# A fused attention and FFN kernel: order of the sync engine's transfers at the start of attention

**Trace summary.** One profiled execution on the slowest core, in us unless ns is written; L12 is line 12 of the kernel. 1 busy time (PEld: TensorE's weight loads), 2 busy tenths in 40 slices (PEclk: granted clock), 3 DMA queues, 4 the chain that ended last, 5 costly groups with the idle time before them and its releaser, 6 DMA issues.

```text
span 1240.0 us, 22071 instructions
## 1 busy us (share of the span) xinstructions
PE 1219.2 (98%) x8074; PEld 856.6 (69%) x8074; DVE 815.8 (66%) x1927; ACT 608.6 (49%) x954; POOL 382.9 (31%) x567
## 2 busy tenths in 40 slices
PE   9999999999999989999999999999989999999999
PEld 7988888888888866444444444444436999888997
DVE  6665665665565488899998989899943444444442
ACT  6455352625253332667666766667666223332222
POOL 3243332423231423232222222233223223332223
PEclk9999999999999999999999999999999999999999
DMA  8020120202020474856665555563021121111100
GB/s 306 1 85 32 55 64 23 65 21 86 1 85 6 109 154 71 134 103 98 99 104 105 87 89 89 97 104 71 23 63 47 46 54 35 47 40 38 49 18 17
DMA packets 85940, 87.45 MB, mean 71 GB/s; under 512 B 16444, under 2 KB 68668, under 8 KB 85564
## 3 DMA queue, kind: packets, MB, share of 16 engines
q1 hardware_dynamic: 85736, 86.02, 32.0%
q10 hardware_dynamic: 96, 0.01, 0.0%
HBM read 51.75 MB, written 33.84 MB: 69 GB/s over the span
## 4 chain that ended last, share of the span: by engine, by line
PE 92%; DVE 2%; ACT 2%; issue 2%; POOL 1%; DMA 1%; SPq 0%; ACTq 0%; POOLq 0%; DVEq 0%
PE big L547 29%; PE bank L576 15%; PE bank L547 12%; PE bank L1851 12%; PE bank L1817 11%; PE big L1836 11%; PE bank L507 1%; PE bank L1814 1%; ACT PT L1253 1%; PE bank L1859 0%; DVE part_mx L1518 0%; DVE X L1434 0%; SPq L801 0%; DVE xn L497 0%; PE big L528 0%
## 5 line engine op out<-in xcount | busy, mean ns | idle before, releaser
L1253 ACT ACTIVATE PT<-big 128x1024 f32<-128x1024 f32 (+3 forms) x384 | 296.5, 810 | 135.9 <-PE big L1836 134.5
L1518 DVE TENSOR_REDUCE part_mx<-bank 128x1 f32<-128x512 f32 (+2 forms) x518 | 328.6, 685 | 37.3 <-PE bank L1817 36.4
L612 ACT ACTIVATE silu<-big 128x512 f32<-128x512 f32 x127 | 75.9, 598 | 270.4 <-PE big L547 252.6
L1817 PE MATMUL bank<-K,Q 96*128 96x128 bf16 (+2 forms) x1280 | 197.1, 262 | 2.0 <-DVE part_mx L1518 1.0
L1836 PE MATMUL big<-Q,K 99*128 99x512 bf16 (+3 forms) x768 | 187.5, 327 | 6.6 <-ACT PT L1253 4.8
L1043 POOL TENSOR_SCALAR_AFFINE_SELECT PT<-PT 128x256 f32<-128x256 f32 x256 | 103.2, 406 | 291.1 <-ACT PT L1253 287.7
L1817 PEld LDWEIGHTS bank<-K,Q 96*128 96x128 bf16 x1280 | 96.6, 97 | 113.6 <-DVE part_mx L1518 53.0
L1851 PE MATMUL bank<-PT,Vg 128*32 128x512 f32 (+3 forms) x1536 | 163.6, 498 | 0.5 <-POOL PT L1043 0.2
L576 PE MATMUL bank<-wd_h,gT_h 128*128 128x256 f32 x512 | 147.2, 287 | 0.4 <-POOL gT_l L699 0.4
L576 PE MATMUL bank<-wd_h,gT_l 128*128 128x256 f32 x512 | 144.2, 282 | 0.0
L576 PE MATMUL bank<-wd_l,gT_h 128*128 128x256 f32 x512 | 144.1, 281 | 0.0
(11 more groups left out here) (243 smaller groups left out, 2144.8 us busy)
## 6 DMA issues: line engine op xcount, KB each, us to landing
Q<-q_parts SPq DMA_DIRECT2D x192, 64.0 KB, 4.8
K<-k_parts SPq DMA_DIRECT2D x96, 128.0 KB, 5.1
v_groups<-va SPq DMA_DIRECT2D x32, 256.0 KB, 2.4
Vg<-v_groups SPq DMA_DIRECT2D x16, 512.0 KB, 7.7
o_groups<-Osb SPq DMA_DIRECT2D x32, 256.0 KB, 2.4
o_in<-o_groups SPq DMA_DIRECT2D x128, 32.0 KB, 1.8
o_in<-o_sums SPq DMA_DIRECT2D x128, 32.0 KB, 1.8
X<-in_x SPq DMA_DIRECT2D x7, 512.0 KB, 9.8
```

What stands on the lines that cost most here:

```text
L612: act.activation(silu[:, j % 2, :], up_bank(f, c, j)[0], ACT.Silu).then_inc(f.silu_done.sem, 1)
L1253: act.activation(PT[:, h0:h0 + 2, 0:w], st[:, :, 0:w], ACT.Exp, scale=SCALE).then_inc(p_done.sem, 1)
L1518: dve.tensor_reduce(part_mx[:, g % 2, col:col + (nh - 1) * CT + 1:CT, slot], s, AX.X, ALU.max).then_inc(ring_free.sem, 1)
L1817: last = pe.matmul(s[:, j * nk * P:(j + 1) * nk * P], Q[g][0:PARTS, qt // CT, h0 + j, qt % CT * P:(qt % CT + 1) * P], K[g][0:PARTS, h0 + j ...
```

**Timings so far.**

| | us |
|---|---|
| profiled execution, its own time | 1241.75 |
| its span in the trace | 1240.0 |
| TensorE (PE) busy | 1219.2 (98%) |
| VectorE (DVE) busy | 815.8 (66%) |
| ScalarE (ACT) busy | 608.6 (49%) |
| GpSimd (POOL) busy | 382.9 (31%) |
| PE busy in 488 to 496 us | 5.79 of 8.00 |
| PE busy in 508 to 516 us | 8.00 of 8.00 |
| PE busy in 516 to 524 us | 6.31 of 8.00 |
| VectorE busy in 508 to 516 us | 7.40 of 8.00 |
| sync engine issues the load of group 2 | from 488.24 |
| sync engine issues the load of group 3 | 498.31 to 507.8 |
| last part of group 1's first row maxima on GpSimd | 500.61, 0.42 long |

**Task.**

```python
x = x + 0.5 * ffn(layernorm(x))
x = x + attn(layernorm(x))      # 16 heads of 16 channels
x = x + 0.5 * ffn(layernorm(x))

def attn(x):
    q, k, v = x @ w_q.T, x @ w_k.T, x @ w_v.T
    mem_out = retrieve(q, memories, memory_norms)   # 4 memories, softmax weighted
    scores = einsum('bhqd,bhkd->bhqk', qh, kh) * 16 ** -0.5
    local = softmax(where(causal, scores, -1e9)) @ vh
    return (sigmoid(gate) * mem_out + (1 - sigmoid(gate)) * local) @ w_o.T
```

**Patch.** The semaphore of a slot's loads counts the 18 transfers of Q and K; the transfer of V has a semaphore of its own, which pv waits on at a group's first step. The sync engine sends the second half of group 0's row maxima (ScalarE did so before), ahead of the load of group 2. In the first turn it sends the first half of group 1's row maxima ahead of the load of group 3, and not behind it. GpSimd does its part of the row maxima at memory tile t ahead of that tile's sum, and not behind it.

```diff
-        stack_in = [Tally(sem(f"stack_in{g}"), 0, 16 * 19) for g in range(GROUPS)]
+        stack_in = [Tally(sem(f"stack_in{g}"), 0, 16 * 18) for g in range(GROUPS)]
+        v_in = [Tally(sem(f"v_in{g}"), 0, 16) for g in range(GROUPS)]
...
-                sp.dma_start(Vg[g][:, :, :], v_dram[b, g, :, :, :]).then_inc(done, 16)
+                sp.dma_start(Vg[g][:, :, :], v_dram[b, g, :, :, :]).then_inc(v_in[g].sem, 16)
...
                     if G:
                         store_o(G - 1, 1)
+                    if first(G):
+                        max_rows(sp, *after_groups(b, g, 1), 0)
                     if not (last and g > 0):
                         if not first(G):
                             sp.wait_ge(pv_done.sem, pv_done.after(G * NQ - 1))
                         load(*after_groups(b, g, 3))
-                    if not (last and g == GROUPS - 1):
+                    if not first(G) and not (last and g == GROUPS - 1):
                         max_rows(sp, *after_groups(b, g, 1), 0)
...
             max_rows(sp, 0, 0, 0)
+            max_rows(sp, 0, 0, 1)
             sp.wait_ge(am_ready.sem, am_ready.after(2 * B * BT - 1))
             load(0, 2)
...
             for t in range(BT):
+                start(beside_half(t, 0))
                 memory_sum(t)
-                start(beside_half(t, 0))
                 start(beside_half(t, 1))
...
-            max_rows(act, 0, 0, 1)
             act.wait_ge(sum_done.sem, sum_done.after(BT - 1))
             exps(0, 0, 0)
             exps(0, 0, 1)
...
                 G = b * GROUPS + g
+                if i == 0:
+                    pe.wait_ge(v_in[g].sem, v_in[g].after(b))
                 if i in FIRST_QUAD:
                     pe.wait_ge(o_out.sem, o_out.after(2 * G + qc - 1))
```

**After the run.** The edit hardly moved the run time (-0.24%).

The kernel after the change took 1239.07 us (median of 22 runs, 1237.02 to 1242.5) against 1242.53 us before (22 runs, 1239.94 to 1243.68). The ratio is 0.9976, with a 95% interval of 0.9971 to 0.9982: faster by about 3.0 us (0.0024 x 1242.53; the two medians lie 3.46 apart).

What follows compares the result with a forecast made beforehand. The prediction took TensorE, busy 98% of the span, to bound the kernel. Gains of 1.05 + 1.69 + 0.3 = 3.0 us, with VectorE perhaps taking some tenths back, gave 1239.1 us, 2.9 less; range 1237.8 to 1240.8 us.

Steps and rivals of the forecast that it cites:

- The stand for group 1's rows: At the start of group 1: TensorE's wait until 520.26 us for late row maxima goes, 1.69 us gained.
- The sum of three terms: Around 440 to 520 us: gains at the first exponential, group 1's start and V's wait add to 3.0 us.
- the first two terms: In group 0: V's wait before the first score, counted as 0.3 us, and the earlier first exponential, 1.05 us.
- the third: At the start of group 1: the wait for its first row maxima goes, 1.69 us gained.
- The first exponential: At the start of group 0: without the row-maxima issue on ScalarE, it and TensorE start about 1.05 us sooner.
- V's 0.9 us: Before group 0's first score: the wait for V goes, but later stages wait for ScalarE and VectorE; about 0.3 us counted.
- Later loads: Loads of groups 2 and 3 start about 2 and 4 us later, but are needed later still.
- The slower way out: Waits of about 3 us each at group 2's first scores and group 1's second-half rows: about 1245 us, chance 0.04.
- VectorE take anything back: In the stretch where VectorE is busy 7.40 of 8.00 us, it may take back some tenths of the gain.

**Why the time came out as foretold, and which steps were not right.**

The prediction was 1239.1 us, 2.9 less than the 1242.0 measured till then, and the kernel after takes 1239.07 us, with a ratio of 0.9976 (0.9971 to 0.9982). **The main cause of the gain is two parts together: the first row maxima of group 1 sent ahead of the load of group 3, and GpSimd's part of group 0's second row maxima made ahead of the memory tile's sum.** The first moved the landing of these rows from 520.1 to 508.2 us and took away TensorE's stand of 1.69 us there; the second shortened its stand for the first exponential from 1.69 to 0.77 us. With these two parts (the second with the sync engine sending), and V's wait as before, the kernel took 1239.72 us, and executions with a mean granted clock of 0.997 or less were 1 of 11, where they were 56 of 67 before. With the early rows alone it took 1242.42 us (ratio 1.0), with the second part alone 1246.61, with all of the change but the early rows 1245.33, with all but the second part 1242.45.

- **The stand for group 1's rows, 1.69 us.** This step was right in mechanism and size. The rows now land at 508.2 us, 9.8 us before they are needed, and in every trace with early rows TensorE gained 1.7 us there.
- **The sum of three terms.** For the whole change the terms do add up while the clock holds: in the trace TensorE gained 1.0 us at the first score, 0.92 at the first exponential and 1.73 at group 1, 3.65 in all, and executions with a mean clock of 1.000 took 1237.67 us (5 of 22) against 1241.19 before (9 of 67), 3.5 less. What the sum does not say is that the first two terms hang on the third. While the rows go behind the load, their landing sets when group 1 starts: with the other parts in place and the rows late, TensorE came 2.29 us ahead, stood 4.44 us until the landing at 520.7, and its granted clock fell to half inside that stand; it left 2.39 us behind. That is why taking the early rows out of the change cost 6.3 us (1239.07 to 1245.33; 5.6 by the ratios) and not 1.7.
- **The first exponential, 1.05 us "with the issue gone from ScalarE".** The stand fell from 1.69 to 0.77 us, so the size was about right (0.92). The issue need not go for that: with ScalarE issuing the transfers as before, but GpSimd's parts made early, the stand was 0.77 us as well. ScalarE had waited for parts that GpSimd made at 490.68, behind the last sum, over 2 us after the first issue. Whether moving the issue alone would have done it too was not run. The time with ScalarE issuing was 1240.04 us, 1.0 over the change, but its clock was at 0.997 or less in 7 of 10 executions; at like clock the two agree within 0.6 us.
- **The granted clock, which the prediction left out.** In the trace of the early rows alone the clock was half for almost 7 us from within the full stand for the exponential, and TensorE fell from 0.44 us ahead to 2.42 behind; the 1.7 us gained at group 1 went to pay for that. When TensorE was given spare matmuls during that stand and just before it, and nothing else was changed, the clock stayed full there and the early rows gave 1240.14 us in place of 1242.42; the mean clock was 0.998 or more in all 11 executions, and 0.997 or less in all 11 without the spare matmuls. So a late exponential can cost by the clock as well as by its own stand; in the traced execution after the change the clock still fell once, for about 3.4 us, and took 1.62.
- **V's 0.9 us, counted as 0.3.** In the trace the term was mis-sized: TensorE was 1.0 us further ahead at the first score and still at 485 us, so the stages behind it did not take it back. In time, the change without V's semaphore took 1239.72 us against 1239.07, and the intervals of the two ratios overlap; the measured part of V is not settled.
- **Later loads.** The load of group 2 was to start about 2 us later and that of group 3 about 4: in the trace they began at 488.36 us, 0.12 later, and at 501.28, 3.0 later. The slower way out, new waits for group 2's scores or for the second half of group 1's rows, did not come: TensorE has no such wait in the trace after, from 484 to 560 us. Nor did VectorE take anything back: the lead was 2.18 us at 520 us and 2.20 at 1228.

That the time agrees to 0.03 us is in part luck. In the trace V gave 0.7 us more than was counted and the clock, counted at nothing, took 1.62; and the median before rose from 1242.0 to 1242.53 us with more runs.

What stays open: the kernel before was traced only in an execution whose clock held, of 1241.75 us, under its median of 1242.53. In most others the clock did fall: the mean was 0.997 or less in 56 of the 67 executions whose clock is on record. If it fell there as with the early rows alone, at a cost of 2.86 us, the stand of 1.69 us at group 1 would have taken up all but 1.17, which gives 1242.9 us (an estimate, 1241.75 and 1.17) where 1242.7 was measured. That would explain why the early rows alone, 1242.42 us, brought next to no time against it; where the clock fell in these executions no trace shows. Nor is it shown why the spare matmuls without the early rows made the kernel slower, 1244.47 us: in the one trace the rows landed 1.2 us later, at 521.3 us, which covers 1.0 us of it.

**What to carry to other kernels.**

Before adding up the waits that a change removes, look for the next event whose time comes from elsewhere, such as the landing of a transfer queued behind a large load; what is won ahead of it is kept only if that event moves too. Small transfers that the next step waits for go ahead of bulk loads that are needed later. And look at what engine makes the data late before moving the instruction that sends it: here, once two short GpSimd operations came first, TensorE's stand was the same 0.77 us whichever engine sent the transfers. Last, look at the mean granted clock of every execution and not of the traced one alone, before a trace stands for the kernel.

**What the hardware showed that was not expected.**

TensorE's granted clock fell to half (1.2 GHz) inside or just behind stands of TensorE of 0.77 to 5.54 us: for about 3.4 us after the change's stand of 0.77 us, at a cost of 1.62 us, and for nearly 7 us from within the stand of 1.7 us with the early rows alone, at a cost of 2.86 (from -0.44 to 2.42). It did not fall each time: the same 1.69 us stand in the kernel before left the clock at 1.00, and so did the stand of 0.77 us in the four other traces that have it. In five of the traces it also fell between about 454 and 461 us, and in traces of kernels with the same code up to there it did not. So one trace's sum can be off by one to three microseconds for this alone, and only the repeated times, with the clock of each, decide.

The Trainium skill describes in "TensorE: Matmul & The Clock Gate", section "HAM oscillation — how this bites in real kernels", how a wait of TensorE for data throttles the clock again, so that the matmuls behind it start at half. The traces here agree in kind, with 0.50 at the stands named above, some of them shorter than the waits for DMA in its example, and the kernel with the early rows and spare matmuls in its stand had the clock at 1.00 from 486 to 500 us and took 2.3 us less than without them.
